# Layer norm statistics by pairs of token groups in a six-layer MoE and attention kernel on one core

## The chip, the cores and the metric

The kernel runs on one core of a Trainium2 chip. The metric is the device time of one execution in microseconds; of the kernel before, three runs are shown. One further execution was profiled, and all rows below are of that one.

## What is computed

`x` holds 2048 tokens of 128 features. Six residual layers follow one another, each on the layer norm of `x`. The reference, cut:

```python
def _layernorm(x, axis=-1, eps=1e-05):
    m = jnp.mean(x, axis=axis, keepdims=True)
    v = jnp.var(x, axis=axis, keepdims=True)
    return (x - m) / jnp.sqrt(v + eps)
...
x = x + 0.5 * _L0_ffn_ref(_layernorm(x), ...)   # F0a: 8 experts, dense gelu, softmax top 2 as weights
x = x + _L0_attn_ref(_layernorm(x), ...)        # A0: 16 heads, latent projections, causal
x = x + 0.5 * _L0_ffn_ref(_layernorm(x), ...)   # F0b: F0a's weights
x = x + 0.5 * _L1_ffn_ref(_layernorm(x), ...)   # F1a: 16 + 1 shared experts, silu, sigmoid top 8
x = x + _L1_attn_ref(_layernorm(x), ...)        # A1: one head, all 2048 keys
x = x + 0.5 * _L1_ffn_ref(_layernorm(x), ...)   # F1b: F1a's weights
```

## The kernel before

`x` stays in SBUF as 16 tiles of 128 tokens. Four tiles (512 tokens) are a group, and a layer works through groups 0 to 3 in turn. A feed-forward layer goes expert by expert within a group; every expert's weight is applied to all tokens and multiplied by the token's routing weight. All products in fp32 are three matmuls of split operands (`_hi`, `_lo`): lines L506, L507 and L508 are such a triple for any layer. A splitting copy on ScalarE (ACT) makes the `_hi` part and a subtraction on VectorE (DVE) the `_lo` part.

Before a group enters a layer it needs a **prelude**, and its steps lie on several engines:

- DVE: statistics `bst` (BN_STATS, one per tile), `mv` (BN_AGGR, one per tile), then twelve small dependent instructions on `nt` that make the inverse root by Newton steps (L407, L410, L413, and three times L417, L420, L423), then the normalised tiles `xn` (L482, one per tile);
- PE: four transposes of `xn` (L493); ACT: the copy `xT_hi` (L498); DVE: `xT_lo` (L502);
- in feed-forward layers: PE the routing logits (`gate_hi`, `gate_lo`), ACT an exponential (L591, with a table load ahead of it and one behind it), DVE nine steps of routing that end in `cwpad` (L596 to L623), PE its four transposes (L575), then copies and DMAs that spread the weights (`cwb`) over the partitions.

The expert loops are written for each engine by hand, and each engine runs its instructions in the order written. A prelude is a Python generator; tables say how many of its steps are written after which piece of work of which expert (`F0_FIRST`, `F0_INNER`, `F0_LAST` for gelu layers; `PE_STEPS`, `ACT_STEPS`, `DVE_STEPS` for silu layers, one table per group). A triple such as `(1, 1, 2)` in `DVE_STEPS` is steps ahead of an expert's `hs_lo`, between `hs_lo` and the next `hs`, and behind that `hs`. `hs` (L1012) is a silu layer's hidden activation, `hs_hi` (L954, ACT) and `hs_lo` (L985, DVE) its split. While group g runs, the prelude of group g+1 is made; while group 3 runs, the start of the next layer. What is left of the next layer's start is written out whole at the end of group 3, ahead of that group's residual (`f0_dve_finish`, `f1_dve_finish`):

```python
        def f0_dve_finish(dve, u, g, following):
            f0_dve_scale(dve, u, E0 - 1)
            f0_dve_add(dve, u, E0 - 1)
            whole(following)
            f0_dve_residual(dve, u, g)
```

In a feed-forward layer the statistics of group 0 are made alone, one layer ahead (`pre_dve_stats`), and those of groups 1 to 3 together in one batch of 12 tiles at the beginning of the layer (`batch_dve_stats`), since only then is all of `x` final. At the start of an attention layer (`start_dve`), groups 0, 1 and 2 each have statistics of their own, and group 3 follows apart.

Of the kernel before, what the change touches and what calls it, by code (L numbers as in the profile page):

```python
# [65 lines left out]
def program(nc, d, out, layers=LAYERS):  # L66
    ctx = ExitStack()
    with ctx:
# [357 lines left out]
        def pre_dve_stats(dve, n, g, xsem, xcount):  # L426

            wait(dve, xsem, xcount)
            base = n * LN
# [8 lines left out]
            yield from inverse_root(dve, ln_step, base + 8, v, y, a, b, mv[:, 0:GT, 1])

        def apart_dve_stats(dve, n, g, xsem, xcount):  # L440

# [4 lines left out]
            dve.wait_ge(lna_step, GT)
            for t in range(GT):
                nc.vector.bn_aggr(mv[:, GT + t, :], bst[:, GT + t, :]).then_inc(lna_step, 1)
            yield
            v, y, a, b = (nt[:, i, GT:2 * GT] for i in range(4))  # L450
            yield from inverse_root(dve, lna_step, 2 * GT, v, y, a, b, mv[:, GT:2 * GT, 1])

        def batch_dve_stats(dve, n, layer, xsem, xcount):

            wait(dve, xsem, xcount)
            base = layer * LNB
            m = (GROUPS - 1) * GT
            for t in range(m):
                nc.vector.bn_stats(bst[:, t, :], x[:, GT + t:GT + t + 1, :]).then_inc(lnb_step, 1)
# [8 lines left out]
            v, y, a, b = (nt[:, i, :] for i in range(4))  # L468
            yield from inverse_root(dve, lnb_step, base + 2 * m, v, y, a, b, mv[:, :, 1])

        def pre_dve_normalise(dve, n, g, layer=None, apart=False):
            t0 = GT if apart else 0
            if apart:
# [1663 lines left out]
```

## Time and profile before

| | |
|---|---|
| runs | 1516.47, 1518.96, 1520.85 us; median 1518.96 us |
| profiled execution, its own time | 1512.85 us |
| its span | 1510.7 us |
| mean granted clock of TensorE | 0.977 of full speed |
| layers within the span | F0a 0 to 237, A0 to 782, F0b to 982, F1a to 1154, A1 to 1337, F1b to 1505 us |

Times in rows are from the start of the span. Bracketed figures are the idle time of the engine ahead of the instruction, and what released it. Matmuls are pipelined, so that the starts of two of them in a row say more than the length of one. On DVE, POOL (GpSimd) and ACT one instruction runs at a time.

### The profile page before, as it was taken

What the parts mean: (1) busy time and instruction counts of PE and PEld (TensorE: products, weight loads), DVE (VectorE), ACT (ScalarE), POOL (GpSimd) and SP (SyncE); (2) the same over time, 40 slices, a digit from 0 to 9 for tenths busy, and PEclk for the clock granted to TensorE, in tenths of its full rate; (3) what the DMA queues carried; (4) which work ended last, traced back from release to release, by engine and by line L of the source; (5) the groups of instructions that cost most, each with busy time, mean ns of one, the idle gap of its engine ahead of it and who ended that gap; (6) DMA issues with size and microseconds to landing.
All of it is one profiled execution on the core that took longest, in us unless ns stands there. A gap on an engine that the chain in (4) does not pass through costs nothing.

```text
span 1510.7 us, 21372 instructions
## 1 busy us (share of the span) xinstructions
PE 1395.3 (92%) x7180; PEld 1009.1 (67%) x7180; DVE 1095.2 (72%) x2583; ACT 939.5 (62%) x1635; POOL 417.4 (28%) x536
## 2 busy tenths in 40 slices
PE   4899997799999999999989999889997799988997
PEld 3678885455555555555557887667775688867776
DVE  5667777888877777778327678877788677767775
ACT  3678883256766767767768888745553455445554
POOL 7100002532252341431100000954552000024554
PEclk9999999899999999999999999999999899999999
DMA  6311110000000000000013111123221100022332
GB/s 189 109 43 43 42 43 1 1 0 2 1 1 1 1 1 1 1 1 1 1 74 139 56 43 43 61 81 109 102 102 62 42 15 22 1 85 85 113 113 84
DMA packets 24236, 72.25 MB, mean 48 GB/s; under 512 B 2624, under 2 KB 13120, under 8 KB 19584
## 3 DMA queue, kind: packets, MB, share of 16 engines
q1 hardware_dynamic: 23408, 70.86, 13.6%
q8 instruction: 57, 0.93, 0.3%
q14 instruction: 51, 0.42, 0.1%
q10 hardware_dynamic: 720, 0.04, 0.0%
HBM read 67.35 MB, written 3.54 MB: 47 GB/s over the span
## 4 chain that ended last, share of the span: by engine, by line
PE 65%; DVE 20%; ACT 7%; issue 6%; POOL 1%; DMA 0%; DVEq 0%; ACTq 0%; POOLq 0%
PE ps L506 12%; PE ps L508 12%; PE ps L507 12%; PE ps L1268 8%; PE ps L1319 8%; PE ps L1298 8%; DVE hs L1012 3%; ACT hs_hi L954 3%; DVE mx L1433 2%; DVE ps L1430 2%; DVE hs_lo L985 2%; PE ps L1717 1%; DVE h_lo L804 1%; DVE xn L482 1%; ACT probx L1407 1%
## 5 line engine op out<-in xcount | busy, mean ns | idle before, releaser
L1433 DVE TENSOR_REDUCE mx<-ps 128x1 f32<-128x384 f32 (+2 forms) x384 | 218.2, 601 | 62.9 <-PE ps L1298 62.2
L1298 PE MATMUL ps<-kT_m,qT_m 128*128 128x512 f32 (+3 forms) x640 | 216.4, 407 | 11.4 <-POOL qT_m L1505 4.6
L793 ACT ACTIVATE h<-ps,b1T 128x512 f32<-128x512 f32 x256 | 166.7, 681 | 77.8 <-PE ps L508 61.1
L1407 ACT ACTIVATE prob<-ps 128x512 f32<-128x512 f32 (+1 forms) x320 | 161.8, 584 | 77.2 <-PE ps L1319 75.8
L804 DVE TENSOR_TENSOR h_lo<-h,h_hi 128x1024 fp32r<-128x1024 f32 x128 | 160.1, 1251 | 59.6 <-ACT h_hi L798 59.6
L1298 PEld LDWEIGHTS ps<-kT_m,qT_m 128*128 128x128 f32 x640 | 116.1, 192 | 99.3 <-DVE mx L1433 37.5
L1430 DVE CUSTOM_DVE_ANT_0 ps<-ps,maskw 128x512 f32<-128x512 f32 (+3 forms) x256 | 155.5, 623 | 32.3 <-PE ps L1298 31.9
L1407 ACT ACTIVATE probx<-ps 128x512 f32<-128x512 f32 (+2 forms) x320 | 135.5, 501 | 61.7 <-PE ps L1319 60.7
L985 DVE TENSOR_TENSOR hs_lo<-hs,hs_hi 128x512 fp32r<-128x512 f32 x136 | 113.7, 836 | 76.2 <-ACT hs_hi L954 75.3
L954 ACT ACTIVATE hs_hi<-hs 128x512 fp32r<-128x512 f32 x136 | 85.9, 631 | 124.3 <-DVE hs L1012 124.3
L907 POOL TENSOR_TENSOR sgw<-sg,cwb1a 128x512 f32<-128x512 f32 x64 | 85.5, 1337 | 273.9 <-ACT sg L971 268.0
L798 ACT ACTIVATE h_hi<-h 128x1024 fp32r<-128x1024 f32 x128 | 135.8, 1061 | 4.1
L1319 PE MATMUL ps<-qT_b,xT_hi 128*128 128x512 f32 (+3 forms) x384 | 120.1, 390 | 1.7 <-ACT probx L1407 1.2
L506 PE MATMUL ps<-xT_hi,M 128*128 128x512 f32 x272 | 112.3, 413 | 5.4 <-ACT sg L971 3.1
L506 PE MATMUL ps<-h_hi,W 128*128 128x512 f32 x256 | 103.2, 403 | 11.0 <-DVE h_lo L804 11.0
L508 PE MATMUL ps<-xT_hi,M 128*128 128x512 f32 x272 | 108.6, 399 | 0.0
L506 PE MATMUL ps<-xT_hi,W 128*128 128x512 f32 x256 | 107.6, 420 | 0.8 <-DVE x L1458 0.8
L507 PE MATMUL ps<-xT_lo,M 128*128 128x512 f32 x272 | 108.3, 398 | 0.0
L907 POOL TENSOR_TENSOR sgw<-sg,cwb1b 128x512 f32<-128x512 f32 x64 | 87.4, 1368 | 68.6 <-ACT sg L971 64.6
L508 PE MATMUL ps<-xT_hi,W 128*128 128x512 f32 x256 | 102.6, 401 | 0.0
L507 PE MATMUL ps<-xT_lo,W 128*128 128x512 f32 x256 | 102.4, 400 | 0.0
L508 PE MATMUL ps<-h_hi,W 128*128 128x512 f32 x256 | 100.6, 393 | 0.0
(235 smaller groups left out, 3020.2 us busy)
## 6 DMA issues: line engine op xcount, KB each, us to landing
cwb<-cwd SPq DMA_DIRECT2D x32, 512.0 KB, 3.6
cwb1a<-cwd SPq DMA_DIRECT2D x16, 1024.0 KB, 4.7
cwb1b<-cwd SPq DMA_DIRECT2D x16, 1024.0 KB, 4.8
wraw<-in_W SPq DMA_DIRECT2D x16, 256.0 KB, 3.3
m1raw<-in_m SPq DMA_DIRECT2D x1, 3264.0 KB, 12.9
w0d<-W SPq DMA_DIRECT2D x1, 2048.0 KB, 8.0
W<-w0d SPq DMA_DIRECT2D x1, 2048.0 KB, 9.6
tabq<-in_rope SPq DMA_DIRECT2D x8, 256.0 KB, 3.0
```

The source lines that it names most:

```text
L506: nc.tensor.matmul(o, w_hi, m_hi, start=start, stop=False)
L507: nc.tensor.matmul(o, w_hi, m_lo, start=False, stop=False)
L508: return nc.tensor.matmul(o, w_lo, m_hi, start=False, stop=stop)
L793: nc.scalar.activation(h[:, c, :], ps[:, c, :], ACT.Gelu, bias=b1T[:, e * CH + c:e * CH + c + 1]).then_inc(h_done, 1)
L804: nc.vector.tensor_tensor(h_lo[:, slot:slot + 2, :], h[:, 2 * pair:2 * pair + 2, :], h_hi[:, slot:slot + 2, :], ALU.subtract).then_inc(h_l ...
L907: nc.gpsimd.tensor_tensor(sgw[:, j % 2, :], sg[:, (j + 1) % 3, :], cwb1[q % 2][:, j % CW1, :], ALU.mult).then_inc(sgw_done, 1)
L985: nc.vector.tensor_tensor(hs_lo[:, e % SLOTS, :], hs[:, e % 2, :], hs_hi[:, e % SLOTS, :], ALU.subtract).then_inc(hs_lo_done, 1)
L1298: nc.tensor.matmul(o, qT_m[:, g % 2, hd, t * P:(t + 1) * P], kT_m[:, k0:k1], start=True, stop=True).then_inc(mx_ps, 1)
L1319: nc.tensor.matmul(ps[:, a0_s_bank(quad, i), jd * P:], keys, queries[:, jd * P:], start=True, stop=True).then_inc(s0_ps, 1)
L1407: nc.scalar.activation(slots(quad, u, hd, hd + 1)[:, 0, jd * P:], ps[:, a0_s_bank(quad, i), jd * P:], ACT.Exp, scale=SCALE0).then_inc(exp0 ...
L1430: nc.vector.tensor_tensor_reduce(out=ps[:, bank, 0:w], in0=ps[:, bank, 0:w], in1=maskw[:, GW - w:], scale=1.0, scalar=NEG, op0=ALU.add, op ...
L1433: nc.vector.tensor_reduce(out=mx0[:, g % 2, t, hd, c:c + 1], in_=ps[:, bank, 0:w], axis=AX.X, op=ALU.max).then_inc(mx_done, 1)
```

## The change

Statistics are made two groups at a time in F0b, F1a and F1b: groups 0 and 1 one layer ahead (in A0's last blocks, in group 3 of F0b, in the last units of A1), groups 2 and 3 during group 0 of the layer. F0a keeps group 0 alone and the batch of three. At the starts of A0 and A1, groups 0 and 1 share one set of statistics, group 2 follows alone and group 3 apart, as before. A pair ahead waits for the residuals of two groups where group 0 alone waited for one (`xs + 2` for `xs + 1`). The buffers `bst`, `mv` and `nt` have a place for each of the 16 tiles.

In the silu layers group 1's prelude, made while group 0 runs, now begins at expert 0: PE's transposes of `xn` go from expert 6 to 1, its logits from 9 to 4, its transposes of `cwpad` from 13 to 12, ACT's steps from 7, 11, 14 to 2, 6, 13. The second pair's statistics come at experts 3 and 4, and its inverse root at 10 to 14. F0b has a table of its own for group 0.

```diff
+        LNB = {}
+        ...
+            parts = [(1, 3)] if name == "F0a" else [(0, 2)] + [(2, 2)] * (name[0] == "F")
...
-        def batch_dve_stats(dve, n, layer, xsem, xcount):
+        def batch_dve_stats(dve, name, first, many, xsem, xcount):
...
+        def pair_dve_norm(dve, name, n, xsem, xcount):
+
+            yield from batch_dve_stats(dve, name, 0, 2, xsem, xcount)
+            pre_dve_normalise(dve, n, 0, (name, 0))
             yield
...
-        def inner_dve(dve, n, r, g, kind, layer, xsem, xcount):
-
-            if g == 1:
-                yield from batch_dve_stats(dve, n, layer, xsem, xcount)
-            pre_dve_normalise(dve, n, g, layer)
-            yield
-            yield from routed_dve(dve, n, r, g, kind, bool(kind))
+        def inner_dve(dve, n, r, g, kind, name, xsem, xcount):
+
+            rest = None
+            if g == 1 and name == "F0a":
+                yield from batch_dve_stats(dve, name, 1, 3, xsem, xcount)
+            elif g == 1:
+                rest = batch_dve_stats(dve, name, 2, 2, xsem, xcount)
+            pre_dve_normalise(dve, n, g, (name, 1 if name == "F0a" else g // 2 * 2))
+            yield
+            routed = routed_dve(dve, n, r, g, kind, bool(kind))
+            next(routed)
+            yield
+            for _ in range(4 if rest else 0):
+                next(rest)
+                yield
+            yield from routed
+            if rest:
+                yield from rest
...
-        PE_STEPS = ({6: 1, 9: 1, 13: 1}, {0: 1, 3: 1, 11: 1}, {0: 1, 3: 1, 11: 1}, {5: 1})
-        ACT_STEPS = ({7: 1, 11: 1, 14: 1}, {1: 1, 5: 1, 12: 1}, {1: 1, 5: 1, 12: 1}, {6: 1})
-        DVE_STEPS = ({0: (2, 2, 2), 1: (2, 2, 2), 2: (2, 2, 2), 3: (1, 0, 0), 7: (0, 0, 1), 11: (1, 1, 2), 12: (1, 2, 2)},
+        PE_STEPS = ({1: 1, 4: 1, 12: 1}, {0: 1, 3: 1, 11: 1}, {0: 1, 3: 1, 11: 1}, {5: 1})
+        ACT_STEPS = ({2: 1, 6: 1, 13: 1}, {1: 1, 5: 1, 12: 1}, {1: 1, 5: 1, 12: 1}, {6: 1})
+        DVE_STEPS = ({0: (0, 0, 1), 2: (0, 0, 1), 3: (0, 1, 1), 4: (0, 1, 1), 7: (0, 1, 1), 8: (1, 1, 1), 9: (1, 1, 1), 10: (1, 1, 0), 11: (1, 1, 0),
+                      12: (1, 1, 1), 13: (1, 1, 1), 14: (1, 1, 1)},
...
-        def start_dve(dve, n, xsem, xcounts):
-            yield from pre_dve_norm(dve, n, 0, xsem, xcounts[0])
+        def start_dve(dve, n, name, xsem, xcounts):
+            yield from pair_dve_norm(dve, name, n, xsem, xcounts[1])
             pre_dve_xT(dve, n, 0)
             yield
-            yield from pre_dve_norm(dve, n + 1, 1, xsem, xcounts[1])
+            pre_dve_normalise(dve, n + 1, 1, (name, 0))
+            yield
             yield from pre_dve_stats(dve, n + 2, 2, xsem, xcounts[2])
...
+        F0B_FIRST = ((1, 0, 0, 0), (0, 0, 0, 0), (0, 0, 0, 1), (2, 2, 0, 2), (0, 0, 0, 1), (2, 2, 1, 1), (0, 0, 0, 3), (3, 3, 2, 2))
...
-        F0_LAST = ((2, 2, 2, 3), (3, 3, 0, 0), (0, 0, 0, 1), (0, 0, 0, 0), (0, 0, 1, 2), (2, 2, 1, 1), (0, 0, 0, 1), (0, 0, 0, 0))
+        F0_LAST = ((3, 2, 3, 3), (3, 3, 0, 0), (0, 0, 0, 1), (0, 0, 0, 0), (0, 0, 1, 2), (2, 2, 1, 1), (0, 0, 0, 1), (0, 0, 0, 0))
...
-                whole(pre_dve_norm(dve, f0b_n, 0, x_done, a0_xs + 1))
+                whole(pair_dve_norm(dve, "F0b", f0b_n, x_done, a0_xs + 2))
```

Three places show what moves. The first is DVE at the end of F0a, between the last group's `yT` and its residual (`x<-ps,x`), before:

```order
L820 TENSOR_TENSOR yT<-acc,ytmp 128x512
L423 SCALAR_TENSOR_TENSOR nt<-nt 128x4
L417 TENSOR_TENSOR nt<-nt 128x4
L420 SCALAR_TENSOR_TENSOR nt<-nt 128x4
L423 SCALAR_TENSOR_TENSOR nt<-nt 128x4
L482 TENSOR_SCALAR xn<-x,mv,nt 128x128 x4
L431 BN_STATS bst<-x 128x6 x4
L435 BN_AGGR mv<-bst 128x2 x4
L407 TENSOR_SCALAR nt<-mv 128x4
...
L423 SCALAR_TENSOR_TENSOR nt<-nt 128x4
L824 SCALAR_TENSOR_TENSOR x<-ps,x 128x512
```

And now:

```order
L836 TENSOR_TENSOR yT<-acc,ytmp 128x512
L426 SCALAR_TENSOR_TENSOR nt<-nt 128x4
L429 SCALAR_TENSOR_TENSOR nt<-nt 128x4
L423 TENSOR_TENSOR nt<-nt 128x4
L426 SCALAR_TENSOR_TENSOR nt<-nt 128x4
L429 SCALAR_TENSOR_TENSOR nt<-nt 128x4
L840 SCALAR_TENSOR_TENSOR x<-ps,x 128x512
```

Of 16 small `nt` steps, four `xn`, four BN_STATS and four BN_AGGR ahead of the residual, five `nt` steps are left (those of group 2's chain); the rest stands earlier in group 3 or is gone with the one chain that groups 0 and 1 now share.

The second is DVE at the beginning of F1a (F1b reads alike), from the last residual of the layer ahead, before:

```order
L824 SCALAR_TENSOR_TENSOR x<-ps,x 128x512
L459 BN_STATS bst<-x 128x6 x12
L465 BN_AGGR mv<-bst 128x2 x4
L1012 TENSOR_TENSOR hs<-sg,ps 128x512
L465 BN_AGGR mv<-bst 128x2 x8
L407 TENSOR_SCALAR nt<-mv 128x12
L410 TENSOR_SCALAR nt<-nt 128x12
L985 TENSOR_TENSOR hs_lo<-hs,hs_hi 128x512
```

And now:

```order
L840 SCALAR_TENSOR_TENSOR x<-ps,x 128x512
L1029 TENSOR_TENSOR hs<-sg,ps 128x512
L476 TENSOR_SCALAR xn<-x,mv,nt 128x128 x4
L1002 TENSOR_TENSOR hs_lo<-hs,hs_hi 128x512
L1029 TENSOR_TENSOR hs<-sgw,ps 128x512
L1002 TENSOR_TENSOR hs_lo<-hs,hs_hi 128x512
L1029 TENSOR_TENSOR hs<-sgw,ps 128x512
L502 TENSOR_TENSOR xT_lo<-ps,xT_hi 128x512
```

The twelve tiles' statistics no longer stand ahead of the first `hs`, and group 1's `xn` stands right behind it.

The third is DVE in the same group 0, from the end of group 1's routing (`cwpad`) on, before:

```order
L623 SCALAR_TENSOR_TENSOR cwpad<-r_ex,r_s 128x64
L985 TENSOR_TENSOR hs_lo<-hs,hs_hi 128x512
L1012 TENSOR_TENSOR hs<-sgw,ps 128x512
...
L482 TENSOR_SCALAR xn<-x,mv,nt 128x128 x4
L985 TENSOR_TENSOR hs_lo<-hs,hs_hi 128x512
```

And now:

```order
L623 SCALAR_TENSOR_TENSOR cwpad<-r_ex,r_s 128x64
L1002 TENSOR_TENSOR hs_lo<-hs,hs_hi 128x512
L413 TENSOR_SCALAR nt<-mv 128x8
L1029 TENSOR_TENSOR hs<-sgw,ps 128x512
L416 TENSOR_SCALAR nt<-nt 128x8
L1002 TENSOR_TENSOR hs_lo<-hs,hs_hi 128x512
L419 TENSOR_SCALAR nt<-nt 128x8
L1029 TENSOR_TENSOR hs<-sgw,ps 128x512
L423 TENSOR_TENSOR nt<-nt 128x8
```

Before, `cwpad` stood ahead of the `hs_lo` of expert 12 and nothing but `hs_lo` and `hs` came until the `xn` of group 2; now it stands three experts earlier, and the second pair's twelve `nt` steps fill the experts behind it, one between `hs_lo` and `hs` in each.

PE's matmuls themselves are the same in number, 4787 rows before and now. In group 0 of F1a and F1b PE comes to `xn` of group 1 after 12 matmuls of 512 columns where it came after 51; from there to the transposes of `cwpad` it had 63 such matmuls and has 93. On every other stretch PE's order is unchanged. DVE has 1889 rows where it had 1914.

## Rows read from the trace of the kernel before

**Rows 1.** The page, chain that ended last: shares of the span by engine.

```profile
PE 65%; DVE 20%; ACT 7%; issue 6%; POOL 1%; DMA 0%; DVEq 0%; ACTq 0%; POOLq 0%
```

**Rows 2.** Timeline of PE: start, length, engine, line, operation, tiles; marks in F1a and F1b.

```profile
982.78 0.48 PE L506 MATMUL ps<-xT_hi,M 128*128 128x512 f32 x1
...
1032.41 0.63 PE L493 MATMUL ps<-identf,xn 128*128 128x128 f32 x4
...
1071.58 0.63 PE L493 MATMUL ps<-identf,xn 128*128 128x128 f32 x4
...
1337.18 0.45 PE L506 MATMUL ps<-xT_hi,M 128*128 128x512 f32 x1
...
1385.62 0.60 PE L493 MATMUL ps<-identf,xn 128*128 128x128 f32 x4
```

**Rows 3.** Waits of PE, 982.7 to 1032.4: us in total, times, longest.

```profile
PE ps L575 <- DVE cwpad L623: 5.2, 1, 5.2
PE ps L506 <- DVE hs L1012: 1.1, 2, 0.7
```

**Rows 4.** Waits of PE, 1337.1 to 1385.7.

```profile
PE ps L575 <- DVE cwpad L623: 3.9, 1, 3.9
```

**Rows 5.** Busy time by engine, 1018 to 1028, then granted clock, DMA share, GB/s.

```profile
1018.00:1028.00 10.00, 7.21 (x22) 5.88 (x23) 6.05 (x10) 3.37 (x6) 2.34 (x3) 0.66 0.29 101
```

**Rows 6.** Timeline of PE at 1027: two matmuls in a row.

```profile
1027.01 0.40 PE L507 MATMUL ps<-hs_lo,M 128*128 128x512 f32 x1
1027.24 0.39 PE L508 MATMUL ps<-hs_hi,M 128*128 128x512 f32 x1
```

**Rows 7.** Timeline of ACT and DVE, 1009 to 1021: group 1's routing.

```profile
1009.68 1.28 ACT L591 ACT_TABLE_LOAD   x1
...
1011.23 0.20 DVE L596 TENSOR_SCALAR r_sc<-r_ex 128x64 f32<-128x64 f32 x1
...
1020.46 0.28 DVE L623 SCALAR_TENSOR_TENSOR cwpad<-r_ex,r_s 128x64 f32<-128x64 f32 x1
```

**Rows 8.** Timeline of ACT and DVE: first `sg` of F1a, and an `xn` beside POOL.

```profile
983.76 0.60 ACT L971 ACTIVATE sg<-ps 128x512 f32<-128x512 f32 x1 [6.34 <-PE ps L508]
...
1121.95 2.14 DVE L482 TENSOR_SCALAR xn<-x,mv,nt 128x128 f32<-128x128 f32 x4
```

**Rows 9.** Timeline of DVE and PE, end of F0a and start of A0.

```profile
237.27 0.15 DVE L423 SCALAR_TENSOR_TENSOR nt<-nt 128x4 f32<-128x4 f32 x1
237.40 0.66 PE L751 MATMUL ps<-identf,yT 128*128 128x128 f32 x4 [1.57 <-DVE yT L820]
...
238.05 1.11 DVE L482 TENSOR_SCALAR xn<-x,mv,nt 128x128 f32<-128x128 f32 x4
...
242.77 0.68 DVE L824 SCALAR_TENSOR_TENSOR x<-ps,x 128x512 f32<-128x512 f32 x1
...
246.60 1.11 PE L493 MATMUL ps<-identf,xn 128*128 128x128 f32 x4 [4.63 <-DVE xn L482]
```

**Rows 10.** Timeline of DVE and PE, group 0 of F0b.

```profile
789.08 2.41 DVE L459 BATCH_NORM_STATS2 bst<-x 128x6 f32<-128x128 f32 x12
...
793.71 0.50 PE L506 MATMUL ps<-h_hi,W 128*128 128x512 f32 x1 [1.21 <-DVE h_lo L804]
```

**Rows 11.** Timeline of DVE, the last blocks of A0.

```profile
743.98 0.26 DVE L1447 RECIPROCAL rden<-ps 128x16 f32<-128x16 f32 x1 [4.40 <-PE ps L1333]
```

**Rows 12.** Timeline of PE at group 3 of F0b, group 3 of F1a, and A1.

```profile
941.99 0.50 PE L506 MATMUL ps<-h_hi,W 128*128 128x512 f32 x1 [0.36 <-DVE h_lo L804]
...
1124.15 0.66 PE L493 MATMUL ps<-identf,xn 128*128 128x128 f32 x4 [1.26 <-DVE xn L482]
...
1300.91 0.66 PE L493 MATMUL ps<-identf,xn 128*128 128x128 f32 x4 [1.61 <-DVE qr L1669]
```

**Rows 13.** Instructions of tile `nt`: count, duration ns min/median/max, first and last start.

```profile
L417 DVE TENSOR_TENSOR nt<-nt x48: 151/163/1186, 6.0 to 1346.7; 128x4 f32<-128x4 f32 x36, 128x12 f32<-128x12 f32 x12
```

**Rows 14.** Waits of PE, 1071.6 to 1154, groups 2 and 3 of F1a.

```profile
PE ps L506 <- DVE hs_lo L985: 2.0, 2, 1.0
```

More of the change, by code:

```diff
@@ L400, in program @@
         LN = 24
-        LNB = 36
+        LNB = {}
+        count = 0
+        for name in layers:
+            parts = [(1, 3)] if name == "F0a" else [(0, 2)] + [(2, 2)] * (name[0] == "F")
+            for first, many in parts:
+                count += 2 * many * GT + 12
+                LNB[name, first] = count
         RT = 15
@@ L424, in inverse_root, with pre_dve_stats @@
                 yield
-        def pre_dve_stats(dve, n, g, xsem, xcount):
+        def pre_dve_stats(dve, n, g, xsem, xcount, step=None):
             wait(dve, xsem, xcount)
-            base = n * LN
-            for t in range(GT):
-                nc.vector.bn_stats(bst[:, t, :], x[:, ds(g * GT + t, 1), :]).then_inc(ln_step, 1)
+            step, base = (ln_step, n * LN) if step is None else (step, 0)
+            for t in range(g * GT, g * GT + GT):
+                nc.vector.bn_stats(bst[:, t, :], x[:, t:t + 1, :]).then_inc(step, 1)
@@ L432, in pre_dve_stats @@
             yield
-            wait_apart(dve, ln_step, base + GT, dve_turn)
-            for t in range(GT):
-                nc.vector.bn_aggr(mv[:, t, :], bst[:, t, :]).then_inc(ln_step, 1)
+            wait_apart(dve, step, base + GT, dve_turn)
+            for t in range(g * GT, g * GT + GT):
+                nc.vector.bn_aggr(mv[:, t, :], bst[:, t, :]).then_inc(step, 1)
             yield
-            v, y, a, b = (nt[:, i, 0:GT] for i in range(4))
-            yield from inverse_root(dve, ln_step, base + 8, v, y, a, b, mv[:, 0:GT, 1])
@@ L440, in apart_dve_stats @@
-        def apart_dve_stats(dve, n, g, xsem, xcount):
+            v, y, a, b = (nt[:, i, g * GT:g * GT + GT] for i in range(4))
+            yield from inverse_root(dve, step, base + 2 * GT, v, y, a, b, mv[:, g * GT:g * GT + GT, 1])
+        def batch_dve_stats(dve, name, first, many, xsem, xcount):
             wait(dve, xsem, xcount)
-            for t in range(GT):
-                nc.vector.bn_stats(bst[:, GT + t, :], x[:, ds(g * GT + t, 1), :]).then_inc(lna_step, 1)
-            yield
[L446 to L451, printed above, removed]
@@ L453, in batch_dve_stats @@
-        def batch_dve_stats(dve, n, layer, xsem, xcount):
[L455 to L459, printed above, removed]
+            m = many * GT
+            base = LNB[name, first] - 2 * m - 12
+            rows = range(first * GT, first * GT + m)
+            for t in rows:
+                nc.vector.bn_stats(bst[:, t, :], x[:, t:t + 1, :]).then_inc(lnb_step, 1)
@@ L460, in batch_dve_stats @@
                 if t % GT == GT - 1:
                     yield
-            wait_apart(dve, ln_step, n * LN, dve_turn)
             wait_apart(dve, lnb_step, base + m, dve_turn)
-            for t in range(m):
+            for t in rows:
                 nc.vector.bn_aggr(mv[:, t, :], bst[:, t, :]).then_inc(lnb_step, 1)
@@ L467, in batch_dve_stats, with pre_dve_normalise @@
                     yield
[L468 to L473, printed above, removed]
+            w = slice(first * GT, first * GT + m)
+            v, y, a, b = (nt[:, i, w] for i in range(4))
+            yield from inverse_root(dve, lnb_step, base + 2 * m, v, y, a, b, mv[:, w, 1])
+        def pre_dve_normalise(dve, n, g, batch=None, apart=False):
+            if batch:
+                dve.wait_ge(lnb_step, LNB[batch])
+            elif apart:
                 dve.wait_ge(lna_step, 20)
-            elif layer is None:
+            else:
                 dve.wait_ge(ln_step, n * LN + 20)
-            else:
-                t0 = (g - 1) * GT
-                dve.wait_ge(lnb_step, layer * LNB + LNB)
             wait(dve, xn_ps, n)
             for t in range(GT):
-                nc.vector.tensor_scalar(xn[:, t, :], x[:, ds(g * GT + t, 1), :], mv[:, t0 + t, 0:1], nt[:, 1, t0 + t:t0 + t + 1],
-                                        ALU.subtract, ALU.mult).then_inc(ln_step, LN - 3 if (apart or layer is not None) and t == 0 else 1)
+                r = g * GT + t
+                nc.vector.tensor_scalar(xn[:, t, :], x[:, r:r + 1, :], mv[:, r, 0:1], nt[:, 1, r:r + 1],
+                                        ALU.subtract, ALU.mult).then_inc(ln_step, LN - 3 if (apart or batch) and t == 0 else 1)
         def pre_dve_norm(dve, n, g, xsem, xcount):
@@ L1890, in a1_dve @@
                 a1_dve_prep(dve, n, g, xs)
-            prelude = prelude_dve(dve, n + 4, f1b_r, 0, 1, x_done, xs + GT) if begun("F1b") else None
+            prelude = prelude_dve(dve, n + 4, f1b_r, 0, 1, x_done, xs + 2 * GT, "F1b") if begun("F1b") else None
             a1_units(dve, a1_dve_unit, prelude)
```

29 lines of the change are left out of this document (16 added, 13 removed), and 2 rows, old and new, of the table DVE_STEPS.

## The prediction, made blind

> **What bounds the kernel.** I read the chain that ended last first, then the waits of PE by stretch, then the timeline where they lie. The chain is mostly PE [rows 1]: the kernel is a long row of matmuls, and a change on DVE counts where PE or that chain stands and waits for DVE. It does so in few places, and the marks show the largest. From the first matmul of F1a to the transposes of group 2's `xn` PE takes 1032.41 − 982.78 = 49.63 us; the next such period, one silu group of the usual course, takes 1071.58 − 1032.41 = 39.17 us; the same first stretch of F1b takes 1385.62 − 1337.18 = 48.44 us [rows 2]. A first stretch holds three matmuls fewer than a usual period, at 1027.24 − 1027.01 = 0.23 us each [rows 6], and lacks one set of four transposes (some 0.3 us), so 39.17 − 1.0 = 38.1 us would do: 11.5 us are lost in group 0 of F1a and 10.3 in that of F1b. PE waits there for `cwpad`, 5.2 us in F1a [rows 3] and 3.9 in F1b [rows 4], then runs at a lower clock (granted 0.66 on the mean over the 10 us around [rows 5], part of them at the lower of the two levels), and has smaller waits at the beginning, for `hs` among others [rows 3].
>
> Why `cwpad` is late stands in the timeline: group 1's exponential comes only at expert 11, its table load at 1009.68, routing on DVE from 1011.23 to 1020.74 [rows 7], while PE has its place for the transposes at expert 13. All of the prelude begins late because twelve tiles' statistics and a chain of twelve `nt` steps come ahead of group 1's `xn`.
>
> **Group 0 of F1a and F1b.** Statistics of groups 0 and 1 now exist when the layer begins, so `xn` stands right behind the first `hs` and group 1's prelude has the spacing of the usual groups, shifted by one expert. I take the usual period's 38.1 us, which holds that spacing's own losses (the table loads of the exponential among them), and add what is new:
>
> - PE reaches the transposes of `xn` after 12 matmuls, 12 × 0.23 = 2.8 us after 982.78, so at 985.6. The first `hs` needs `sg`, ready at 983.76 + 0.60 = 984.4 [rows 8], and takes about 0.65; the four `xn` take 1.11 [rows 9], beside POOL's multiplication up to 2.14 [rows 8]. That gives 986.2 to 987.2: PE waits 0.6 to 1.6 us, I take 1.2. The waits for `hs` of before (1.1 us [rows 3]) are in part replaced by it, since DVE's first `hs` no longer stands behind 2.4 us of statistics.
> - The second pair's 12 `nt` steps lie at experts 10 to 14, one of them between `hs_lo` and `hs` in each. The nearest place with that density is group 3 of F1a, where PE lost 2.0 us to `hs_lo` [rows 14]; so 0 to 2.0 here, and I take 0.8, as it has two experts after it in which DVE can catch up. The pair's 16 statistics instructions at experts 3 and 4 lie in DVE's wait for ACT's `hs_hi`; I add nothing.
>
> So 2.0 us above the usual, and a gain of 11.5 − 2.0 = 9.5 us in F1a and 10.3 − 2.0 = 8.3 in F1b. From below: all three additions at their worst, and a restart at the lower clock once, gives 7 and 6; from above, no addition at all, 11 and 10.
>
> **End of F0a, start of A0.** PE's back transposes of the last `yT` were over at 237.40 + 0.66 = 238.06, but the residual that reads them began at 242.77, behind the rest of the next start [rows 9]. Now five `nt` steps stand between; four took 238.05 − 237.27 = 0.78 [rows 9], so the residual begins at 238.3: 4.4 us earlier. Group 2's `xn`, for which PE waited 4.63 us [rows 9], follows the residual and moves with it. PE's four transposes there took 1.11 us where such a set takes 0.66 elsewhere [rows 9, 12], since PE came out of the wait at the lower clock; DVE waits for ACT's copy of them, so about 0.5 more come back. I take 5.0, between 4.4 and 5.2. What moved ahead (four statistics, four `xn` of group 1) goes into F0a's group 3, where DVE waits for PE and ACT between `h_lo` and the scaling; cost nothing, and at most the 1.1 us of `xn` if that cover fails.
>
> **F0b.** In group 0 the 12 BN_STATS took 2.41 us from 789.08 and held back an `h_lo` for which PE waited 1.21 us [rows 10]. Only four `xn` stay at that place, so the wait goes: with its restart 1.4 us. The second pair's statistics move to expert 3; some 2.3 us against DVE's idle time of about as much there, so the gain is 0.4 to 1.4, taken at 1.4. In group 3 the pair for F1a takes 8 statistics instructions more, about 1.1 us; DVE is tight there, PE waits 0.36 us for `h_lo` [rows 12]. I take a loss of 0.75, between 0.3 and 1.1. In A0's last blocks the pair's extra 1.1 us lies in 4.40 us of idle DVE time ahead of 743.98 [rows 11]: nothing.
>
> **Start of A1, and A1.** In group 3 of F1a the pair (0, 1) stands where group 0 alone stood. DVE has no idle time ahead of its `xn`, for which PE waited 1.26 us [rows 12]: 8 instructions more lengthen the wait by 1.1 (0.5 to 2.0). The chain of group 1 that leaves the end of F1a brings nothing, as PE's first products of A1 are late for the lower clock there and not for DVE. Before F1b, two `nt` steps more stand ahead of group 0's `xn`, which PE awaits behind `qr` [rows 12]: a loss of 0.4, or none.
>
> **Waits for another semaphore.** The pair ahead waits for a second residual. In F0b, group 1's residual is two groups old when group 3 begins; in A0 it is written one block of work ahead of the wait; behind a waiting DVE would stand `h_lo` and PE behind that. I see no place where it is late, and add nothing. No DMA is added; those that spread group 1's weights are issued earlier in F1, on SP's queue, where nothing then stands before them.
>
> **The sum.** 9.5 + 8.3 + 5.0 + 1.4 − 0.75 − 1.1 − 0.4 = 22.0 us. Against the profiled execution's own time, 1512.85 − 22.0 = 1490.9. That execution was 6.1 us below the median of the runs; against the median it is 1518.96 − 22.0 = 1497.0 us, which is my forecast. The bounds add up to 6 + 7 + 4.4 + 0.4 − 1.1 − 2.0 − 0.4 = 14.3 and to 11 + 10 + 5.2 + 1.4 − 0.3 − 0.5 = 26.8 us: 1492.2 to 1504.7, and with some 2 us for the runs' own spread 1490 to 1507.
>
> **Rivals.**
>
> *The bound moves to DVE beside POOL.* A two-input `nt` step takes 163 ns at the median and up to 1186 [rows 13]; the long ones lie beside POOL's multiplications. If two steps of each of the experts 7 to 14 are held for 0.6 us more, of which half lies in DVE's wait for ACT, DVE loses 8 × 0.6 = 4.8 us a layer, PE behind it, and the F1 gain falls by half: 1497 + 9 = 1506. For it: `xn` at 2.14 us [rows 8]. Against it: group 3 of F1a has that density and lost only 2.0 [rows 14]. The Trainium skill has a rule on it (SBUF — State Buffer, Who interferes with whom): a DVE instruction with two SBUF inputs and a GpSimd instruction that reads SBUF hold one port pair by turns, and the second "fully blocks". The trace bears it out in the longest step, seven times the median one, and not in the usual step [rows 13]. Chance 0.11.
>
> *A0's gain is not passed on.* If the start of A0 then waits for PE's projections or POOL's stacks instead, the 5.0 go: 1502. Against it: all of A0's first projections follow that residual, and PE idled 4.63 us for it [rows 9]. Chance 0.09.
>
> *Only the removed instructions count.* Two chains of 12 steps and one row fewer are 25 DVE instructions; at 0.2 us from one to the next, 5.0 us, the waits merely changing their releaser: 1514. A rule of the Trainium skill points that way (VectorE: DVE Perf Modes, Rules for kernel authors): on chained DVE operations "Minimize op *count*, not sems". The trace speaks against it: PE waits 5.2 us in one place [rows 3], for an order of work and not for a count. Chance 0.05.
>
> *Slower.* With `xn`, statistics, routing and `nt` steps from expert 0 to 14, DVE's round of `hs_lo`, ACT's `hs_hi` and `hs` could take longer per expert than PE's 9 × 0.23 = 2.1 us, and PE then runs at DVE's pace through the whole group. It decides from 22 / (2 × 11) = 1.0 us per expert over the eleven experts with steps (2 to 4 and 7 to 14) in both layers; at one `nt` step of 1.19 us [rows 13] per expert the loss is 2 × 11 × 1.19 = 26 us, so 1497 + 26 = 1523. Against it: in groups 1 and 2 routing lies just as dense at three experts and costs PE nothing of that size [rows 2]. Chance 0.03.
>
> **Chances.** The forecast has 0.72 with its own range, 1490 to 1505. About 0.3% (4.6 us) is what a measurement of this kernel can tell from no change. Faster by over 0.3%: the forecast, the first two rivals and most of the third, 0.94. Within 0.3%: the rest of the third and a little of the fourth, 0.03. Slower: 0.03. The range 1490 to 1507 takes in the first two rivals and leaves out the last two and the tails.
>
> **What would show it.** In the profile after: PE's wait for `cwpad` (L575) gone in both F1 layers, the clock full in these stretches, and the first stretch of F1a about 40 us long; a new PE wait of about 1 us for `xn` just after F1a's start; the residual of F0a's last group right behind five `nt` steps, and PE's 4.63 us wait below 1 us; PE's wait in F1a's group 3 for `xn` near 2.4 us. Wrong would be a new long wait of PE for `hs_lo`, `xT_lo` or `cwpad` in group 0, or a start of A0 that is no earlier against the end of F0a.

## The result, and the profile after

The changed kernel took 1504.24 us in the median of four runs (1503.40 to 1504.62), the kernel before 1517.72 us in the median of its four (1516.24 to 1520.85). The ratio is 0.9916 with a 95% interval from 0.9892 to 0.9940: 13.5 us by the medians, faster by more than 0.3%. The forecast was 1497.0 us, so 22.0 us of gain; the range, 1490 to 1507, holds the result. Some 60% of the forecast gain is there, and the question is which terms were smaller.

The profiled execution after took 1504.36 us. Its page, first the span, then busy time, share and instructions:

```profile
span 1502.2 us, 21343 instructions
PE 1394.8 (93%) x7180; PEld 1012.4 (67%) x7180; DVE 1089.1 (72%) x2559; ACT 940.1 (63%) x1635; POOL 418.0 (28%) x536
```

DVE has 24 instructions fewer than the 2583 of before (the prediction counted 25), and 6 us less to do. That is not where the time went; the marks in the silu layers say more. Timeline of PE, after, at the places of [rows 2]:

```profile
980.92 0.48 PE L506 MATMUL ps<-xT_hi,M 128*128 128x512 f32 x1
...
984.39 0.66 PE L493 MATMUL ps<-identf,xn 128*128 128x128 f32 x4 [0.41 <-DVE xn L476]
...
1023.16 0.63 PE L493 MATMUL ps<-identf,xn 128*128 128x128 f32 x4 [0.28 <-DVE xn L476]
...
1333.65 0.45 PE L506 MATMUL ps<-xT_hi,M 128*128 128x512 f32 x1
...
1376.67 0.90 PE L493 MATMUL ps<-identf,xn 128*128 128x128 f32 x4
```

Group 0 of F1a takes 1023.16 − 980.92 = 42.24 us for 49.63, that of F1b 1376.67 − 1333.65 = 43.02 for 48.44. Waits of PE, after, in F1a's stretch, 980.8 to 1023.1, to be read against [rows 3]:

```profile
PE ps L506 <- ACT sg L988: 3.0, 2, 2.3
PE ps L767 <- DVE yT L836: 1.7, 1, 1.7
PE ps L493 <- DVE xn L476: 0.4, 1, 0.4
```

The wait for `cwpad` (5.2 us) is gone, and so are those for `hs`; the new wait for `xn` at the layer's start is 0.4 us. (The row for `yT` belongs to the end of F0b and was there before.) In their place stands a wait of 2.3 us for ACT's `sg` at the end of the group. F1b has the same, and just behind it PE's clock fell to the lower of its two levels (granted 0.83 on the mean over 1368 to 1378): the four transposes at 1376.67 took 0.90 us for 0.63.

At the start of A0 the timeline of DVE and PE, after, answers to [rows 9]:

```profile
239.42 0.68 DVE L840 SCALAR_TENSOR_TENSOR x<-ps,x 128x512 f32<-128x512 f32 x1
...
243.29 0.66 PE L493 MATMUL ps<-identf,xn 128*128 128x128 f32 x4 [0.72 <-DVE xn L476]
...
248.08 1.28 DVE L1129 TENSOR_TENSOR rp<-ps,rope 128x512 f32<-128x512 f32 x2
...
249.42 0.66 PE L493 MATMUL ps<-identf,xn 128*128 128x128 f32 x4 [2.71 <-DVE rp L1129]
```

The wait of 4.63 us for group 2's `xn` is 0.72 now, and a wait of 2.71 us for the rotary product `rp` follows it, where it was 0.72 before. In F0b the `h_lo` of group 0 is free of its wait; group 3 has a longer one. Timeline of DVE and PE, after, against [rows 10, 12]:

```profile
786.78 1.11 DVE L476 TENSOR_SCALAR xn<-x,mv,nt 128x128 f32<-128x128 f32 x4
...
940.14 0.50 PE L506 MATMUL ps<-h_hi,W 128*128 128x512 f32 x1 [1.47 <-DVE h_lo L820]
```

**The stages side by side.** Both kernels were profiled a second time, unchanged (before_again and after_again, below). A stage is the time between two marks on PE: the transposes of a `yT` or an `xn`, or a layer's first matmul. Microseconds:

| stage, by PE's marks | before, two profiles | after, two profiles | difference of means | predicted |
|---|---|---|---|---|
| start to last `yT` of F0a | 237.4, 238.4 | 238.7, 238.2 | +0.6 | 0 |
| to the `xn` of group 3 in A0 | 15.8, 15.8 | 10.7, 10.7 | −5.1 | −5.0 |
| to the first `xn` of F0b | 495.0, 495.8 | 497.1, 496.7 | +1.5 | 0 |
| to the `xn` of group 1 in F0b | 52.6, 52.0 | 51.1, 51.2 | −1.2 | −1.4 |
| to the first matmul of F1a | 182.0, 182.0 | 183.4, 183.3 | +1.3 | +0.75 |
| group 0 of F1a | 49.6, 48.5 | 42.2, 43.3 | −6.3 | −9.5 |
| rest of F1a | 122.2, 121.9 | 124.0, 124.2 | +2.1 | +1.1 |
| A1 | 182.6, 185.7 | 186.5, 183.7 | +1.0 | +0.4 |
| group 0 of F1b | 48.4, 49.6 | 43.0, 42.9 | −6.1 | −8.3 |
| rest of F1b | 118.6, 118.6 | 119.1, 119.2 | +0.6 | 0 |
| sum | | | −11.6 | −22.0 |

Between two profiles of the same kernel a stage moves by up to 1.2 us, and A1 by 3; the first stage, whose code is the same in nine profiles of the changed kernel and its variants, took 237.2 to 241.5 us. Differences of about half a microsecond say little here. The sum of the means, −11.6, is near the −13.5 of the medians; the first pair of profiles alone would have given only 1502.2 − 1510.7 = −8.5.

### The profile page after: what moved, and what is told of

Its sections match the earlier page's. It is cut to its first block and busy times, and to the rows that moved or that the text cites. A ratio compares the mean times of both kernels' runs of the same rounds, so it can differ in the third digit from the quotient of the medians.

```text
span 1502.2 us, 21343 instructions
## 1 busy us (share of the span) xinstructions
PE 1394.8 (93%) x7180; PEld 1012.4 (67%) x7180; DVE 1089.1 (72%) x2559; ACT 940.1 (63%) x1635; POOL 418.0 (28%) x536
## 5 line engine op out<-in xcount | busy, mean ns | idle before, releaser
L1002 DVE TENSOR_TENSOR hs_lo<-hs,hs_hi 128x512 fp32r<-128x512 f32 x136 | 110.5, 813 | 68.9 <-ACT hs_hi L971 66.7
L814 ACT ACTIVATE h_hi<-h 128x1024 fp32r<-128x1024 f32 x128 | 135.8, 1061 | 4.1
L506 PE MATMUL ps<-h_hi,W 128*128 128x512 f32 x256 | 102.7, 401 | 11.5 <-DVE h_lo L820 11.5
L507 PE MATMUL ps<-h_lo,W 128*128 128x512 f32 x256 | 101.0, 395 | 0.0
```

The source lines that it names most:

```text
L506: nc.tensor.matmul(o, w_hi, m_hi, start=start, stop=False)
L507: nc.tensor.matmul(o, w_hi, m_lo, start=False, stop=False)
L814: nc.scalar.activation(h_hi[:, slot:slot + 2, :], h[:, c - 1:c + 1, :], ACT.Copy).then_inc(h_hi_done, 1)
L1002: nc.vector.tensor_tensor(hs_lo[:, e % SLOTS, :], hs[:, e % 2, :], hs_hi[:, e % SLOTS, :], ALU.subtract).then_inc(hs_lo_done, 1)
```

## The experiments

Each is compared with the 1504.24 us of the changed kernel. The kernel before, run beside them, had medians of 1517.28 us (f1_late, nt_aside, nt_short, a0_start_old), 1516.84 (nt_spread, spread_chain) and 1515.75 (a1_start_old, spread_a1_old), against 1517.72 beside the changed kernel, so differences of medians are off by up to 2 us. The ratios, each to the kernel before run beside it, are not; the changed kernel's is 0.9916.

### The silu layers' preludes put back

```diff
+                if kind:
+                    yield from rest
+                    rest = None
...
-        PE_STEPS = ({1: 1, 4: 1, 12: 1},
-        ACT_STEPS = ({2: 1, 6: 1, 13: 1},
+        PE_STEPS = ({6: 1, 9: 1, 13: 1},
+        ACT_STEPS = ({7: 1, 11: 1, 14: 1},
+        DVE_STEPS = ({0: (2, 2, 2), 1: (2, 2, 2), 2: (2, 2, 0), 3: (1, 0, 0), 7: (0, 0, 1), 11: (1, 1, 2), 12: (1, 2, 2)},
```

> The changed kernel with one part undone: in F1a and F1b group 1's prelude stands at its old experts again (PE 6, 9, 13; ACT 7, 11, 14), the second pair's statistics and nt steps ahead of it at experts 0 to 2. All the pairs stay. Theory (the time of the change came from the earlier prelude in the silu layers): PE's wait for cwpad is back, 4 to 5 us in each layer with a stretch at the lower clock, the first stretch of F1a is near 48 us again, and the time rises by 9 to 13 us from 1504, to 1513 to 1517. Rival (only the removed instructions count): the instructions removed are the same, so the time stays within 2 us of 1504.

Median 1511.78 us (1506.31 to 1515.13, eight runs), ratio to before 0.9962 (0.9943 to 0.9982): 7.5 us above the changed kernel, 7.0 by the ratios. Group 0 took 47.42 us in F1a and 47.74 in F1b, 4.7 and 4.8 us more than the means of the changed kernel. Waits of PE in F1a's stretch, 979.1 to 1026.5:

```profile
PE ps L575 <- DVE cwpad L623: 5.1, 1, 5.1
PE ps L506 <- DVE hs L1031: 0.9, 2, 0.5
```

The number of instructions is that of the changed kernel, and the wait of [rows 3] is back. So the rival that only counts removed instructions falls, and more than half of the whole gain is in when group 1's prelude is made. The time came out below the expected 1513: by the stages 9.5 us were due, and the median shows 7.5. The rule of the Trainium skill that was weighed for that rival (VectorE: DVE Perf Modes, Rules for kernel authors) says to keep the number of DVE operations low. No run here speaks against it as a rule, but here the place of the steps was worth 7.5 us and their number was the same.

### The nt steps out of the gap between hs_lo and hs

```diff
-        ... 10: (1, 1, 0), 11: (1, 1, 0),
-                      12: (1, 1, 1), 13: (1, 1, 1), 14: (1, 1, 1)},
+        ... 10: (1, 0, 1), 11: (2, 0, 1),
+                      12: (2, 0, 1), 13: (2, 0, 1), 14: (1, 0, 1)},
```

> The changed kernel with one change: the second pair's nt steps in the silu layers, at experts 10 to 14, all stand behind hs or ahead of hs_lo, where DVE waits for ACT's hs_hi; none is left between hs_lo and hs. Theory (steps between hs_lo and hs that are held behind POOL's multiplication delay hs, so that ACT and PE end group 0 with a wait of 2.3 us for sg): that wait falls to under 1 us in both layers, the time falls by 3 to 6 us, to 1498 to 1501. Rival (it is the number of steps per expert that counts, wherever they stand): the wait stays between 2 and 3 us or grows, the time stays within 1.5 us of 1504.

Median 1503.76 us (1502.07 to 1506.00), ratio 0.9910 (0.9885 to 0.9935): the same. Group 0 took 43.03 and 43.22 us. Here the theory fell. Timeline of DVE and POOL of this kernel, and its waits of PE in that stretch:

```profile
1015.91 1.12 DVE L423 TENSOR_TENSOR nt<-nt 128x8 f32<-128x8 f32 x1
...
1017.35 1.80 DVE L1002 TENSOR_TENSOR hs_lo<-hs,hs_hi 128x512 fp32r<-128x512 f32 x1
...
1017.31 1.29 POOL L924 TENSOR_TENSOR sgw<-sg,cwb1b 128x512 f32<-128x512 f32 x1 [0.30 <-ACT sg L988]
```

```profile
PE ps L506 <- ACT sg L988: 2.9, 2, 2.2
PE ps L506 <- DVE hs_lo L1002: 0.5, 1, 0.5
```

Three steps in one gap fill it, one of them was held to 1.12 us, and then `hs_lo` itself began 0.04 us behind POOL's next multiplication and took 1.80 us for 0.69. The step that collides is another one, and the loss is the same.

### The second pair without its Newton steps

The nine Newton steps of `nt` in F1a and F1b are left out for groups 2 and 3, and the last of the three steps that stay counts for them.

```diff
-            for k in range(3):
+            for k in range(0 if short else 3):
```

> The changed kernel without the nine Newton steps of the second pair (groups 2 and 3) in F1a and F1b, so that these groups are normalised with a first estimate only; it leaves out 18 DVE instructions in all. Theory (these steps cost what is lost at the end of group 0): PE's wait for sg at the end of group 0, 2.3 us, goes in both layers, and the time falls by 4 to 7 us to 1497 to 1500. Rival (the loss there comes from the routing or the exponential of group 1): the wait stays above 1.5 us and the time falls by at most 2 us.

Median 1500.46 us (1493.51 to 1503.88), ratio 0.9899 (0.9872 to 0.9927), 3.8 us below the changed kernel; group 0 took 40.73 and 40.38 us, so 2.0 and 2.6 less. Waits of PE in F1a's stretch, 980.6 to 1021.3:

```profile
PE ps L506 <- ACT sg L988: 1.9, 2, 1.2
```

The longest wait for `sg` fell from 2.3 to 1.2 us. Half of it belongs to these steps, and half does not. The time fell by a little less than the expected 4 us; its interval takes in the changed kernel's ratio, and the profile is of the fastest of the four runs, so it is the stretches that show the effect. What makes the other 1.2 us stays open. It is there in every kernel with the early prelude; in the usual groups the wait is 0.4. In this trace ACT's copy `cwT` for group 1 (0.58 us at 1011.73) stands ahead of an `sg`, POOL's next two multiplications then follow one another without a gap (3.01 us from 1013.07), and the `hs_lo` beside them takes 1.07 us for 0.69; no run takes one of these away.

### The same steps spread over the group

```diff
+        DVE_STEPS = ({0: (0, 0, 1), 1: (0, 1, 1), 2: (0, 1, 1), 3: (0, 1, 1), 4: (1, 0, 1), 5: (1, 0, 1), 6: (1, 0, 1), 7: (0, 1, 1), 8: (1, 1, 1),
+                      9: (1, 1, 1), 10: (1, 0, 1), 11: (1, 0, 1), 12: (1, 0, 1)},
...
+            for _ in range(3 if rest and kind else 0):
+                next(rest)
+                yield
             next(routed)
             yield
-            for _ in range(4 if rest else 0):
+            for _ in range(8 if rest and kind else 4 if rest else 0):
```

> The changed kernel with the second pair's work in the silu layers spread out: its statistics at experts 1 to 3, seven nt steps at 3 to 6, which had no steps, the other five at 10 to 12, and none between hs_lo and hs; experts 13 and 14 are free of steps. Theory (what is lost at the end of group 0 comes from DVE being behind when the group ends, because the nt steps lie dense at experts 10 to 14; without the nine Newton steps 1.2 us of PE's 2.3 us wait for sg were left): that wait falls to 1.3 us or less in both layers, and the time by 2 to 4 us, to 1500 to 1502. Rival (each step costs its time wherever it stands in the group): the wait moves to an earlier expert, as a wait for hs, xT_lo or cwpad, and the time stays within 1.5 us of 1504.

Median 1497.07 us (1496.21 to 1500.66), ratio 0.9876 (0.9854 to 0.9897): 7.2 us below the changed kernel, more than expected. Group 0 took 40.53 and 40.20 us. All nine Newton steps are there, and the stretch is as short as without them. Waits of PE, 981 to 1021.7:

```profile
PE ps L506 <- ACT sg L991: 1.2, 1, 1.2
PE ps L493 <- DVE xn L476: 0.4, 1, 0.4
PE ps L506 <- DVE xT_lo L502: 0.3, 1, 0.3
```

Five of the `nt` steps in F1a's group 0 are held here too, for 2.8 us more than their usual 0.16 each, against 3.7 us in the changed kernel. So the loss is in the steps being dense at experts 10 to 14, with too little behind them in which DVE could catch up, and not in each step. (The second pair's statistics move too, from experts 3 and 4 to 1 to 3; in nt_short they stay, and the stretch is as short.) The stages account for 2.2 + 2.7 = 4.9 us of the 7.2 (6.1 by the ratios); where the rest lies is not shown.

### Four steps into an idle gap at the start of A0

```diff
-                go_on(chain, 3)
+                go_on(chain, 7)
```

> The kernel nt_spread with one more change: at the start of A0 four more nt steps of group 3 stand ahead of group 2's xT_lo, where DVE waited 0.9 us for ACT's xT_hi in the changed kernel. Theory (DVE's own order is the next limit at the start of A0, since PE waits 2.7 us there for the rotary product rp): PE's wait falls by about 0.8 us, and the time by 0.5 to 1 against nt_spread. Rival (POOL's stacks take it back): PE's wait for kstack and qT_m grows by as much and the time is the same.

Median 1494.95 us (1494.09 to 1496.04), ratio 0.9858 (0.9836 to 0.9881): 2.1 us below the kernel nt_spread, and 9.3 us below the changed kernel. It is the lowest median of all, level with spread_a1_old below. The stage from the last `yT` of F0a to the `xn` of group 3 is 9.94 us for 10.72; of the 2.1 us only these 0.8 lie where the edit is, and 0.8 more lie in the stage ahead of it, whose code is the same. Waits of PE at the start of A0, 238.6 to 265:

```profile
PE ps L1318 <- POOL qT_m L1525: 3.7, 1, 3.7
PE ps L1310 <- POOL kstack L1503: 2.7, 2, 1.4
PE ps L493 <- DVE rp L1132: 1.9, 1, 1.9
```

The wait for `rp` fell by 0.8 us and POOL took nothing of it back.

### The start of A0 as before

```diff
+            if name == "A0":
+                yield from pre_dve_norm(dve, n, 0, xsem, xcounts[0])
...
+                yield from pre_dve_norm(dve, n + 1, 1, xsem, xcounts[1])
```

> The changed kernel with the start of A0 as before: groups 0 and 1 have statistics of their own again, and 16 nt steps, the xn of group 1 and the statistics of group 2 stand ahead of F0a's last residual. Theory (the earlier residual is worth what A0's first projections gain, less what the next limits take back): PE's wait for group 2's xn is back near 4.6 us, and the time rises by 3 to 5 us, to 1507 to 1509. Rival (the start of A0 is bound by the next steps on DVE and POOL, which give all of it back): the time stays within 1 us of 1504.

Median 1505.38 us (1504.17 to 1506.61), ratio 0.9922 (0.9897 to 0.9947): 1.1 us above the changed kernel, less than expected and not distinct from none. Waits of PE at the start of A0, 239.4 to 270, of this kernel:

```profile
PE ps L493 <- DVE xn L476: 5.4, 2, 4.9
PE ps L1315 <- POOL kstack L1508: 1.7, 2, 0.9
PE ps L493 <- DVE rp L1137: 1.1, 1, 1.1
```

And of the changed kernel, 238.6 to 266:

```profile
PE ps L1315 <- POOL qT_m L1522: 3.8, 1, 3.8
PE ps L1307 <- POOL kstack L1500: 2.7, 2, 1.4
PE ps L493 <- DVE rp L1129: 2.7, 1, 2.7
```

In the stages the old start costs 16.07 for 10.72 us, 5.3 more, and the longer wait for `rp` (2.7 us for 1.1) already lies within the 10.72. The stretch behind it, up to 60 matmuls into the attention, takes 46.27 us for 48.47 and 48.15, 2.0 less: the changed kernel gives 2 of its 5 us back at once. The waits show POOL's stacks there (2.7 us for 1.7), but what differs is the clock. Busy time by engine over the 10 us from group 3's `xn`, then granted clock, DMA share and GB/s; the changed kernel in its two profiles, this kernel, and spread_a1_old (below), in which the start of A0 is the new one:

```profile
249.40:259.40 10.00, 8.62 (x36) 6.83 (x36) 6.48 (x10) 4.99 (x11) 3.18 (x10) 0.83 0.01 2
249.00:259.00 10.00, 8.64 (x36) 6.85 (x36) 6.58 (x10) 5.15 (x11) 3.21 (x10) 0.84 0.00 0
255.50:265.50 10.00, 7.92 (x40) 6.01 (x40) 7.39 (x11) 5.75 (x12) 4.54 (x13) 1.00 0.00 0
248.30:258.30 10.00, 7.90 (x40) 6.02 (x40) 7.43 (x11) 5.75 (x12) 4.55 (x13) 1.00 0.01 2
```

From group 3's `xn` to the attention's first matmul PE takes 16.2 to 16.4 us in the eight profiles in which the new start is followed by a stretch at the lower clock, 14.75 in spread_a1_old, where it is not (spread_chain, with the same code there, has 0.83 over 248.6 to 258.6), and 14.8 in the three profiles with the old start. In these the clock was low ahead of the `xn` (granted 0.78 over 237.4 to 253.1 in the kernel before, 0.79 over 239.5 to 255.5 here), and in the changed kernel full there (1.00 over 238.7 to 249.4). So the give-back is a stretch at the lower clock behind the shorter start; why one profile in nine is without it stays open. 3.3 us stay in the trace at this point. That the medians show 1.1 (0.9 by the ratios) is within what their intervals leave open (each some 3.7 us wide to either side), and they do not exclude the rival, by which nothing stays.

### The start of A1 as before

```diff
+            if name == "A1":
+                yield from pre_dve_norm(dve, n, 0, xsem, xcounts[0])
...
-                     {0: (1, 1, 1), 1: (1, 1, 1), 2: (1, 1, 2), 3: (1, 1, 2),
+                     {0: (1, 1, 1), 1: (1, 1, 1), 2: (1, 1, 1), 3: (1, 1, 1),
```

> The changed kernel with the start of A1 as before: groups 0 and 1 have statistics of their own again, four statistics tiles instead of eight in F1a's group 3. Theory (the pair's extra work in group 3, where DVE has no idle time, does not hold xn but the round of hs and hs_lo, and PE meets it at the group's end): PE's waits for hs_lo in groups 2 and 3 of F1a fall from 3.1 to about 2.0 us, the stretch from F1a's second group to its last back transposes falls by 1.5 to 2.0 us, and A1's start does not get longer; the time falls by 1 to 2 us against 1504. Rival (the one chain less at the end of F1a pays for it): A1's start gets longer by as much, the time is the same or higher.

Median 1500.33 us (1498.86 to 1505.18), ratio 0.9904 (0.9887 to 0.9921), 3.9 us below the changed kernel by the medians, 1.8 by the ratios, which alone do not tell the two apart. The stage from F1a's second group to its last back transposes took 121.95 us for 123.96 and 124.24. Waits of PE in groups 2 and 3 of F1a, 1061 to 1147.1, first the changed kernel, then this one:

```profile
PE ps L506 <- DVE hs_lo L1002: 3.1, 3, 1.0
PE ps L506 <- ACT yT L976: 1.5, 1, 1.5
PE ps L493 <- DVE xn L476: 1.3, 1, 1.3
```

```profile
PE ps L506 <- DVE hs_lo L1008: 2.0, 2, 1.0
PE ps L493 <- DVE xn L476: 1.3, 1, 1.3
PE ps L506 <- ACT yT L982: 1.0, 1, 1.0
```

The pair at this place costs 2.1 us, and A1's start (18.49 us from there to the `xn` of its last group, for 18.87 and 19.46) did not need it. This kernel has one chain of `nt` steps more than the changed one and is not slower.

The same put on the fastest kernel:

> The kernel spread_chain with the start of A1 as before. By the theory of a1_start_old the time falls by 1 to 2 us against 1495; by the rival it is the same or higher.

Median 1495.40 us (1492.59 to 1496.92), ratio 0.9857 (0.9839 to 0.9875), against 1494.95: no difference. Its groups 2 and 3 of F1a are 1.7 us shorter in the trace (122.51 us for 124.20), but the rest of A0 behind those 60 matmuls is 1.7 us longer, 450.33 for 448.59. Here too the clock differs: granted 0.91 over 722.3 to 742.3, where spread_chain has 1.00 over 722.6 to 742.6, with PE busy for 18.63 us in both and 112 matmuls in place of 125. That longer stretch is also in the trace of a0_start_old (450.30, with 0.91 over 729.5 to 749.5) and in no other. A1 is 2.2 us longer as well (186.46 for 184.25). Whether the gain in F1a is to be had on top of the others stays open.

### Both kernels profiled again

> The kernel before, unchanged, profiled once more. Its first profile had A1 from group 3's xn to F1b's first matmul in 163.5 us, the changed kernel's in 167.7 us, though their work there is nearly the same. Theory (TensorE's clock falls in A1 in some executions and not in others, and the first profile of before happened to be one with few such stretches, which is why the two profiles differ by 8.5 us and the medians by 13.5): A1 takes 165 to 168 us here and the time is above 1515. Rival (the change itself made A1 4 us longer): A1 takes 163 to 164 us again.

1516.93 us, as expected above 1515; A1's stretch, 168.82 us, came out a little above the expected 165 to 168.

> The changed kernel, unchanged, profiled once more. Theory (clock in A1 varies from execution to execution): A1 from group 3's xn to F1b's first matmul takes another time than 167.7 us, between 163 and 168, while the losses in group 0 of F1a and F1b (a wait of 2.3 us for sg in each) and the start of A0 repeat within 0.3 us. Rival (the change made A1 longer): 167 to 168 us again.

1502.00 us. PE's waits for `sg` at the end of group 0 repeated (2.3 us the longest in both layers), and so did the start of A0 (10.73 us for 10.72); group 0 of F1a took 1.0 us more, with the clock at 0.83 over 1016 to 1026. A1 from the `xn` of its last group to F1b's first matmul took 163.50 and 168.82 us in the kernel before, 167.65 and 164.24 in the changed one. Busy time by engine over that stretch, then granted clock, DMA share and GB/s; kernel before, first and second profile, then the changed kernel, first and second:

```profile
1171.30:1334.90 163.60, 147.08 (x967) 129.89 (x966) 120.51 (x280) 78.36 (x122) 0.00 (x0) 0.96 0.09 30
```

```profile
1171.30:1340.00 168.70, 151.75 (x970) 134.70 (x968) 119.74 (x278) 79.43 (x122) 0.00 (x0) 0.93 0.09 28
```

```profile
1166.00:1333.60 167.60, 150.50 (x970) 133.38 (x969) 120.94 (x286) 79.74 (x122) 0.00 (x0) 0.94 0.08 28
```

```profile
1167.00:1331.30 164.30, 146.35 (x971) 129.66 (x969) 120.53 (x286) 79.29 (x122) 0.00 (x0) 0.97 0.08 28
```

DVE and ACT have nearly the same work in all four; the length goes with the granted clock, 0.96 and 0.97 in the short ones, 0.93 and 0.94 in the long ones. The change did not make A1 longer: it varies from one execution to the next, in both kernels.

## Why the prediction was right in its direction and too large in its size

**The right part.** The bottleneck was read rightly: PE's wait for `cwpad` was the largest single loss, it went, and f1_late brings it back with the same instructions. The start of A0 gained 5.06 us at its place for 5.0 predicted, F0b's group 0 1.2 for 1.4, and its group 3 lost 1.1 us, the end of its bounds (45.92 us in both profiles before, 47.04 and 47.02 after, from the transposes of group 2's `yT` to F1a's first matmul). PE's wait for the `xn` of F1b's group 0 grew by 0.5 us (1.6 to 2.1 in both profiles of each) for 0.4.

**The step that failed** is the addition to group 0 of F1a and F1b, "2.0 us above the usual". The gain there was 6.3 + 6.1 = 12.4 us for 9.5 + 8.3 = 17.8. Of its two parts the first was too large: PE waits 0.4 us for the early `xn`, where 1.2 was taken. The second was far too small: "0 to 2.0 here, and I take 0.8, as it has two experts after it in which DVE can catch up". The wait at the end is 2.3 us, in F1b (and in F1a of the second profile) with matmuls at the lower clock behind it. Timeline of DVE and POOL, after, there:

```profile
1013.37 1.25 DVE L429 SCALAR_TENSOR_TENSOR nt<-nt 128x8 f32<-128x8 f32 x1
...
1014.74 0.69 DVE L1002 TENSOR_TENSOR hs_lo<-hs,hs_hi 128x512 fp32r<-128x512 f32 x1
1015.34 1.25 DVE L426 SCALAR_TENSOR_TENSOR nt<-nt 128x8 f32<-128x8 f32 x1
1016.52 0.68 DVE L1029 TENSOR_TENSOR hs<-sgw,ps 128x512 f32<-128x512 f32 x1
...
1013.30 1.30 POOL L924 TENSOR_TENSOR sgw<-sg,cwb1b 128x512 f32<-128x512 f32 x1 [1.34 <-ACT sg L988]
1014.77 1.80 POOL L924 TENSOR_TENSOR sgw<-sg,cwb1b 128x512 f32<-128x512 f32 x1 [0.17 <-ACT sg L988]
```

Two steps of 0.16 us lasted 1.25 each. The first began 0.07 us behind POOL's multiplication and ended with it, at 1014.62 and 1014.60; the second ended with the next one, at 1016.59 and 1016.57. In between, `hs` began 3.75 us behind the `hs` ahead of it, where 2.06 is usual in this stretch, and ACT's `hs_hi` and `sg` followed it. That is the mechanism of the first rival, with fewer and longer holds: five `nt` steps are held in each group 0, 3.7 us in all, where the rival took two steps of 0.6 us at each of eight experts; 5.4 us of the F1 gain went where it took 9. That the hold makes `hs` slip is read from these times; no run takes POOL's multiplication away. The rule of the Trainium skill that stood beside it (SBUF — State Buffer, Who interferes with whom) says that the second of two such instructions "fully blocks", and the two ends agree with it to 0.02 us. That the steps were not slow in themselves but dense is shown by nt_spread, which has all of them and lost 1.2 us in place of 2.3; the argument from group 3 of F1a [rows 14] took its 2.0 us as an upper bound, and it was none.

**The second rival** decided a third of its term. The start of A0 gained 5.1 us and gave 1.7 back within the next 50 us (46.29 and 46.90 us before, 48.47 and 48.15 after). It did so by another way than the rival's, PE's projections or POOL's stacks: PE's clock, low within the long start of before, is full in the short one and falls behind it; spread_a1_old, with the short start and no such fall, takes 46.63. The prediction booked the end of the lower clock at the transposes as a gain of 0.5 us and put its return at nothing. Its argument, that PE idled 4.63 us for this one residual, was true of that wait and said nothing of the next.

**Group 3 of F1a** lost 2.1 us for 1.1, and elsewhere than predicted: the wait for `xn` stayed at 1.3 us, and the extra statistics came out as a third wait of 1 us for `hs_lo` at the group's end. a1_start_old shows that the pair there is the cause.

**Against the bounds**, F1a's gain of 6.3 us lies below the 7 that were meant as its worst case, and F1b's 6.1 at its 6; the start of A0, F0b and the rest of F1a lie within theirs or 0.1 us beside. A0 behind its start, put at nothing, lost 1.5 us; A1's 1.0 is less than its two profiles differ by. The fourth rival, DVE slower than PE through the whole group, is seen only at the group's end.

## What to carry to other kernels

When a wait is removed by making its cause earlier, look for what the moved work now stands beside: twelve small steps cost nothing where DVE had gaps and 2.5 us a layer where they lay dense ahead of a group's end. Ask of each removed wait what comes next, the next wait and the clock, and subtract it: here 1.7 of 5 us at the start of A0, as a stretch at the lower clock moved behind it. And profile a kernel twice before comparing stages: one stage of 165 us moved by 5 us between two executions of the same program.

## What was not expected of the hardware

The first rival took 0.6 us for such a hold: a DVE instruction on eight columns was held for the whole of a POOL multiplication on 512 (1.25 us for 0.16), and so was a long one, `hs_lo` (1.80 us for 0.69). TensorE's granted clock over A1, with the same work, was 0.96 and 0.93 in two executions of the kernel before, and the stage 163.5 and 168.8 us long. Behind the new start of A0 it was 0.83 over 10 us in spread_chain and 1.00 in spread_a1_old, with the same code there.
